# A graph attention layer: stored row blocks of the last batch built chunk by chunk, and another order of the last finishes

### What does this kernel compute?

```python
h  = maximum(layernorm(x), 0)              # x: 8 x 2048 x 256, f32
Wh = h @ W                                 # W: 256 x 256
e  = (Wh @ a1)[:, :, None] + (Wh @ a2)[:, None, :]
e  = where(e >= 0, e, 0.2 * e)
att = softmax(where(adj > 0, e, -9e15), axis=1)   # over the rows of each column; adj: 8 x 2048 x 2048
out = x + elu(att @ Wh)
```

### What was edited?

In the last batch the first two of the eight stored blocks are no longer stored blocks: their 6 matmuls per chunk are issued two steps after the chunk, into `pre`, and read once at the end by ACT. Steps after the last chunk handle the six blocks that are left, in rotation in three banks (`acc_st` and the two of `tp`). The pairs of the end are finished in another order, two blocks singly, the sum with x on DVE in place of POOL, and the transfers out are issued one step earlier, before the loads. In every batch the largest score of a chunk is kept in an added column of `prob`, so that one leaky relu treats both, and DVE makes the next mask (and the offset) before it splits v and the attention values.

```diff
...
-        prob = sb("prob", [P, 2, N], F32)
+        prob = sb("prob", [P, 2, N + 2], F32)
...
-            g, late = divmod(s + 20, 4)
+            g, late = divmod(s + 19, 4)
...
         def block_at(s):
-            n = s - 9
-            return n if 0 <= n <= LAST else None
+            n = s - 9 if s <= LAST + 1 else s - 9 + EXTRA
+            return n if 0 <= n <= LAST and kept(n) else None
+
+
+
+        EXTRA = 2
+        LAST_BATCH = CH - C
+
+        def kept(n):
+            return n < LAST_BATCH or n % G >= EXTRA
...
         def stored_bank(n):
-            return pre if n > LAST - G and n % 2 == 0 else acc_st
+            if n <= LAST - G:
+                return acc_st[:]
+            return (acc_st[:], tp[:, 0, :], tp[:, 1, :])[n % 3]
...
         ORDER = {2: [4], 3: [0], 5: [1], 7: [2], 9: [3], 11: [5], 13: [6], 15: [7]}
-        ORDER_LAST = {2: [4], 3: [0], 4: [5], 5: [1], 6: [6], 7: [2], 8: [7], 9: [3]}
+
+        ORDER_LAST = {2: [4, 0], 3: [1], 4: [5], 5: [2, 6], 6: [7, 3], 7: [8]}
...
+        def single(k):
+            b, i = finishing[k]
+            return b == B - 1 and i in (3, 8)
+
+        def width(k):
+            return FO if single(k) else 2 * FO
...
+            def load_y(step):
+                for k in finish(step):
+                    wait(sp, y_out[k % RY], 16 * (k // RY))
+                    sp.dma_start(y_buf(k), rows_of(x, k)).then_inc(x_res_in[k % RY], 16)
+
+            def send_y(step):
+                for k in finish(step):
+                    wait_for_y(sp, k)
+                    sp.dma_start(rows_of(out, k), y_buf(k)).then_inc(y_out[k % RY], 16)
...
-                for k in finish(s + 1):
-                    wait(sp, y_out[k % RY], 16 * (k // RY))
-                    sp.dma_start(y[:, k % RY], rows_of(x, k)).then_inc(x_res_in[k % RY], 16)
-                for k in finish(s - 2):
-                    wait_for_y(sp, k)
-                    sp.dma_start(rows_of(out, k), y[:, k % RY]).then_inc(y_out[k % RY], 16)
+                if s <= CH + 2:
+                    load_y(s + 1)
...
                 if n > LAST - G:
-                    if q < 2:
-                        pe.wait_ge(part_ready, firsts(n - 1))
-                    else:
-                        pe.wait_ge(z_stored, seconds(n) - 2)
+                    pe.wait_ge(part_ready, firsts(n))
+                    pe.wait_ge(scores, CH)
+                    pe.wait_ge(z_stored, seconds(n) - 3)
...
+            def extra_blocks(c):
+                pe.wait_ge(lo_stored, c + 1)
+                if c == LAST_BATCH:
+                    pe.wait_ge(v_ready, CH)
+                    pe.wait_ge(f_ready, CH)
+                p_st = stored[:, c // G % 2, c % G]
+                v_c = v[:, c % RV]
+                for q in range(EXTRA):
+                    rows = slice(q * P, (q + 1) * P)
+                    z = pre[:, q * FO:(q + 1) * FO]
+                    nc.tensor.matmul(z, p_st[:, 0, rows], v_c[:, 0, :], start=(c == LAST_BATCH and q == 0), stop=False,
+                                     skip_group_check=True)
+                    nc.tensor.matmul(z, p_st[:, 0, rows], v_c[:, 1, :], start=False, stop=False,
+                                     skip_group_check=True)
+                    last = nc.tensor.matmul(z, p_st[:, 1, rows], v_c[:, 0, :], start=False, stop=(c == LAST),
+                                            skip_group_check=True)
+                last.then_inc(extra_done, 1)
...
+                if chunk(s - 2) and s - 2 >= LAST_BATCH:
+                    extra_blocks(s - 2)
                 if n is not None:
                     store_block(n)
...
-                p = prob[:, c % 2, :]
+                p, p_top = prob[:, c % 2, 0:N], prob[:, c % 2, 0:N + 1]
                 f2 = f12[:, f2_col(c):f2_col(c) + 1]
-                nc.scalar.activation(most[:, c % R:c % R + 1], top[:, c % R:c % R + 1], ACT.Prelu, bias=f2, alpha=ALPHA
-                                     ).then_inc(most_s, 1)
-                nc.scalar.activation(p, p, ACT.Prelu, bias=f2, alpha=ALPHA).then_inc(leaky, 1)
-                act.wait_ge(most_s, c + 1)
-                nc.scalar.activation(shift[:, c % R:c % R + 1], most[:, c % R:c % R + 1], ACT.Copy, scale=-1.0
+                nc.scalar.activation(p_top, p_top, ACT.Prelu, bias=f2, alpha=ALPHA).then_inc(leaky, 1)
+                act.wait_ge(leaky, c + 1)
+                nc.scalar.activation(shift[:, c % R:c % R + 1], prob[:, c % 2, N:N + 1], ACT.Copy, scale=-1.0
                                      ).then_inc(shift_s, 1)
                 if j == 1 and b > 0:
                     take_direct(b - 1, 1)
-                act.wait_ge(leaky, c + 1)
                 act.wait_ge(shift_s, c + 1)
                 wait(act, total_s, c - R + 1)
                 nc.scalar.activation(p, p, ACT.Exp, bias=shift[:, c % R:c % R + 1],
...
+            def take_extra():
+                act.wait_ge(extra_done, C)
+                nc.scalar.activation(part[:, 0:EXTRA, :].rearrange("p m o -> p (m o)"), pre[:], ACT.Copy, scale=k_out
+                                     ).then_inc(z_extra, 1)
...
+                if s == CH + 1:
+                    take_extra()
                 for k in finish(s):
                     finish_relu(k)
+                    if s > CH:
+                        finish_exp(k)
                 if chunk(s + LEAD + 2):
                     normalise(s + LEAD + 2)
                 for k in finish(s):
-                    finish_exp(k)
+                    if s <= CH:
+                        finish_exp(k)
                 if chunk(s):
                     split_high_stored(s)
...
                 wait(dve, lo_stored, c - 1)
-                wait(dve, most_s, c - R + 1)
                 nc.vector.tensor_tensor_reduce(
-                    out=prob[:, c % 2, :], in0=tp_b, in1=f1_row[:, b % 2, :], scale=1.0, scalar=-3.0e38,
-                    op0=ALU.add, op1=ALU.max, accum_out=top[:, c % R:c % R + 1]).then_inc(scores, 1)
+                    out=prob[:, c % 2, 0:N], in0=tp_b, in1=f1_row[:, b % 2, :], scale=1.0, scalar=-3.0e38,
+                    op0=ALU.add, op1=ALU.max, accum_out=prob[:, c % 2, N:N + 1]).then_inc(scores, 1)
...
             def finish_elu(k):
                 dve.wait_ge(z_exp, k + 1)
-                nc.vector.scalar_tensor_tensor(out=elu[:, k % RE, :], in0=elu[:, k % RE, :], scalar=-1.0,
-                                               in1=h_prime(k), op0=ALU.add, op1=ALU.max).then_inc(elu_ready, 1)
+                e = elu[:, k % RE, 0:width(k)]
+                nc.vector.scalar_tensor_tensor(out=e, in0=e, scalar=-1.0, in1=h_prime(k), op0=ALU.add, op1=ALU.max
+                                               ).then_inc(elu_ready, 1)
+                if k >= summed_by_dma:
+                    dve.wait_ge(elu_ready, k + 1)
+                    dve.wait_ge(x_res_in[k % RY], 16 * (k // RY + 1))
+                    pair = y_buf(k).rearrange("p t f -> p (t f)")
+                    nc.vector.tensor_tensor(pair, pair, e, ALU.add).then_inc(y_ready, 1)
...
+                if offset_at(s) is not None and s >= 0:
+                    make_offset(offset_at(s))
+                if chunk(s + 2) and s >= 0:
+                    make_mask(s + 2)
                 if s == 0:
...
-                if chunk(s + 2) and s >= 0:
-                    make_mask(s + 2)
-                for k in finish(s - 1):
+                for k in finish(s - 1 if s <= CH + 1 else s):
                     finish_elu(k)
...
```

More of the change, by code:

```diff
@@ L95, in graph_attention @@
         minus_one = sb("minus_one", [P, 1], F32)
-        top = sb("top", [P, R], F32)
-        most = sb("most", [P, R], F32)
         shift = sb("shift", [P, R], F32)
@@ L137, in graph_attention @@
         scores = sem("scores")
-        most_s = sem("most_s")
         leaky = sem("leaky")
@@ L150, in graph_attention @@
         direct_done = sem("direct_done")
+        extra_done = sem("extra_done")
+        z_extra = sem("z_extra")
         stored_done = sem("stored_done")
@@ L244, in block_at, with done @@
         def block_at(s):
-            n = s - 9
-            return n if 0 <= n <= LAST else None
+            n = s - 9 if s <= LAST + 1 else s - 9 + EXTRA
[4 more added lines that the diff above has]
+            return n < LAST_BATCH or n % G >= EXTRA
         def first_half(n):
             return n // G % 2 == 0
+        blocks = [n for n in range(CH) if kept(n)]
+        place = {n: k for k, n in enumerate(blocks)}
+        def done(n):
+            return place[n] + 1
         def firsts(n):
-            g, q = divmod(n, G)
-            return (g + 1) // 2 * G + (q + 1 if g % 2 == 0 else 0)
+            return len([m for m in blocks if m <= n and first_half(m)])
         def seconds(n):
-            return n + 1 - firsts(n)
+            return len([m for m in blocks if m <= n and not first_half(m)])
         def stored_bank(n):
-            return pre if n > LAST - G and n % 2 == 0 else acc_st
+            if n <= LAST - G:
```

(64 more changed lines are left out.)

### Where does the old version spend its time?

One profiled execution on the slowest core, in us unless ns is written; L12 is line 12 of the kernel. 1 busy time (PEld: TensorE's weight loads), 2 busy tenths in 40 slices (PEclk: granted clock), 3 DMA queues, 4 the chain that ended last, 5 costly groups with the idle time before them and its releaser, 6 DMA issues. The chain is left out here.

```text
span 1004.4 us, 23981 instructions
## 1 busy us (share of the span) xinstructions
PE 958.5 (95%) x8988; PEld 835.2 (83%) x8988; DVE 875.3 (87%) x1261; ACT 929.5 (93%) x1472; POOL 544.0 (54%) x574
## 2 busy tenths in 40 slices
PE   8878999999999999999999999999999999999996
PEld 6656888898888888888888888888888888888886
DVE  7799988999899998899988998899988988798763
ACT  3799999999999999999999999999999999998983
POOL 5445543655545655655556565465565554555534
PEclk9999999999999999999999999999999999999999
DMA  9577657889969978888978987888996987889535
GB/s 222 89 100 116 99 100 119 153 152 161 165 115 164 166 141 157 134 160 158 168 132 137 168 156 148 140 152 152 160 168 114 163 148 125 160 116 147 96 73 168
DMA packets 199061, 142.13 MB, mean 142 GB/s; under 512 B 7329, under 2 KB 187809, under 8 KB 198946
## 3 DMA queue, kind: packets, MB, share of 16 engines
q0 software_dynamic: 140160, 81.80, 60.4%
q1 hardware_dynamic: 58786, 58.81, 19.6%
HBM read 176.16 MB, written 16.84 MB: 192 GB/s over the span
## 5 line engine op out<-in xcount | busy, mean ns | idle before, releaser
L696 DVE CUSTOM_DVE_ANT_0 prob<-tp,f_row 128x2048 f32<-128x2048 bf16 x128 | 292.1, 2282 | 10.5 <-DMA f_row<-f_scratch 10.5
L435 PE MATMUL acc_st<-v,stored 128*128 128x256 f16 x992 | 270.2, 272 | 9.2 <-ACT part L558 5.1
L437 PE MATMUL acc_st<-v,stored 128*128 128x256 f16 x992 | 270.3, 273 | 0.0
L436 PE MATMUL acc_st<-v,stored 128*128 128x256 f16 x992 | 270.3, 272 | 0.0
L530 ACT ACTIVATE prob<-prob,shift 128x2048 f32<-128x2048 f32 x128 | 256.5, 2004 | 9.9
L521 ACT ACTIVATE prob<-prob,f 128x2048 f32<-128x2048 f32 x128 | 255.6, 1997 | 0.0
L808 POOL TENSOR_TENSOR direct<-prob,inv 128x1024 f16<-128x1024 f32 x128 | 242.4, 1894 | 10.0
L802 POOL TENSOR_SCALAR small_total<-total 128x1 f32<-128x1 f32 x128 | 28.7, 224 | 401.9 <-ACT prob L530 401.9
L453 PE MATMUL acc<-v,direct 128*128 128x256 f16 x1024 | 231.4, 273 | 4.8 <-ACT z_direct L564 4.8
L455 PE MATMUL acc<-v,direct 128*128 128x256 f16 x1024 | 231.3, 273 | 0.0
L710 DVE SCALAR_TENSOR_TENSOR direct<-prob,inv,direct 128x1024 f16<-128x1024 f32 x128 | 163.1, 1274 | 23.3 <-POOL direct L808 22.3
(11 more groups left out here) (85 smaller groups left out, 1344.6 us busy)
## 6 DMA issues: line engine op xcount, KB each, us to landing
raw<-in_adj POOLq DMA_DIRECT2D x64, 1024.0 KB, 10.0
y<-in_x SPq DMA_DIRECT2D x64, 256.0 KB, 2.9
out<-y SPq DMA_DIRECT2D x64, 256.0 KB, 2.2
y<-elu POOLq DMA_DIRECT2D x56, 256.0 KB, 4.3
x_in<-in_x SPq DMA_DIRECT2D x108, 128.0 KB, 3.7
f_row<-f_scratch SPq DMA_DIRECT2D x31, 256.0 KB, 6.4
stored<-in_x SPq DMA_DIRECT2D x4, 512.0 KB, 5.9
f_scratch<-f_t SPq DMA_DIRECT2D x124, 0.5 KB
```

Source lines behind the costliest of these rows:

```text
L435: nc.tensor.matmul(bank[:, 0:FO], p_st[:, 0, rows], v_c[:, 0, :], start=(c == 0), stop=False)
L436: nc.tensor.matmul(bank[:, 0:FO], p_st[:, 0, rows], v_c[:, 1, :], start=False, stop=False)
L437: last = nc.tensor.matmul(bank[:, 0:FO], p_st[:, 1, rows], v_c[:, 0, :], start=False, stop=(c == G - 1))
L696: nc.vector.tensor_tensor_reduce(out=prob[:, c % 2, :], in0=tp_b, in1=f1_row[:, b % 2, :], scale=1.0, scalar=-3.0e38, op0=ALU.add, op1=ALU ...
```

### How long did it take before?

| | before |
|---|---|
| time, median of 3 | 1007.6 us |
| the profiled execution | 1006.23 us, its span 1004.4 us |
| PE busy | 958.5 us (95%) |
| ACT busy | 929.5 us (93%) |
| DVE busy | 875.3 us (87%) |
| POOL busy | 544.0 us (54%) |
| granted TensorE clock, 600 to 700 us | 1.00 |

### Faster or slower?

The kernel now needs 1.7% less time.

The changed kernel takes 989.69 us (median of 4 runs, 988.09 to 992.6), the kernel before on the same chip 1007.14 us (median of 4): a ratio of 0.9832, 95% interval 0.9804 to 0.986, or 17.4 us less. The profiled execution of the changed kernel spans 986.3 us against 1004.4.

A forecast was written before the change was run, and what follows sets the result against it. The prediction took PE to bound the middle, with ACT close behind, and ACT to set the pace in the last batch. Its terms, -5.2 + 0.65 + 2 - 1.5 - 0.5 = -4.5 us, gave 1003.1 us, range 998.5 to 1007.5.

The forecast's parts named there:

- PE bounds the middle, so that the steady steps can give back very little: Middle of the run: PE busy 98.64 of 100 us, no matmul removed, so steady steps give back very little.
- the merged leaky relu is worth perhaps 0.5 us: Where ACT leads: one small ACT instruction less in each step, worth perhaps 0.5 us.
- DVE absorbs the earlier mask, and the danger is PE's wait for v's low half: Steady steps: idle DVE absorbs the 0.69 us mask; otherwise 110 steps lose 0.1 us of PE each, 1014 us; slower 0.12.
- 5.2 us off the end, 0.65 us back: After the last chunk: two stored blocks of 2.62 us go, 5.2 us less; chunk 127 leaves 6 matmuls, 0.65 us.
- 2 us of the extra matmuls on the path: Last batch: net 4.6 us more PE work, part falling into PE's holes, 2 us lengthening the path.
- 1.5 us off the tail: Behind PE's last block, 7.8 us needed: single blocks and a sum on DVE shorten it by 1.5 us only.

### Why was the prediction wrong?

The forecast was 1003.1 us with a range of 998.5 to 1007.5; 989.69 us was measured, below the range, though on the side that was forecast. The main cause of the measured outcome: in the seven batches before the last, ACT set the pace of most steps and not PE, so the two small changes there, one short ACT instruction less in each step and another order of DVE's short work, gave 12.2 us of the 17.4. With these two alone the kernel took 994.56 us for 1006.78, and with the work on the last batch and the end alone 1001.89.

- **That PE bounds the middle, so that the steady steps can give back very little: this is the step that failed.** It took 98.64% PE busy for full. With the last four of the mask's 16 transposes done twice in each step, 28 us of PE work, the kernel before took only 5.0 us longer (1011.24 for 1006.2 us), and 98 of its 127 steps kept their length within 0.02 us. PE's first product with W of a step started right behind its input from ACT (`h_t`, the normalised chunk of x) in 46 of 95 steps of the middle of the kernel before. Such waits hardly show in PE's busy share, as a matmul's record is 0.27 us long and matmuls start every 0.109 us. ACT, at 97.0%, was the nearer limit. PE alone was the limit only near the end of the first batch, where the added transposes lengthened four steps by their whole 0.22 us and the missing ACT instruction shortened them by nothing.
- **That the merged leaky relu is worth perhaps 0.5 us: too low.** Alone it gave 7.8 us (999.01 for 1006.78 us). The instruction was priced only where ACT was thought to lead, in the last batch, but without it 91 of all 127 steps became shorter, by about 0.09 us each (7.51 us became 7.43).
- **That DVE absorbs the earlier mask, and the danger is PE's wait for v's low half: half right.** The danger did not come: in the step shown v's low half (what fp16 leaves of Wh) ended 0.92 us ahead of the transposes. But two things were missed. DVE's offset of the normalisation waited 0.9 us for POOL's root once in each of six batches, which held up the scores and then ACT; put a step later alone it gave 5.7 us (1000.5 for 1006.2 us). And the mask, once moved, shared its time with POOL. It grew itself, from 0.69 to 1.07 us on average, which DVE could absorb; but once in each of six batches it lay beside POOL's `inv`, one over the sum of the exps, which then took 1.07 us for 0.58, and ACT waited for that. With mask and offset moved the gain was 3.7 us. In the changed kernel this costs about 0.5 us in four of the six batches.
- **5.2 us off the end, 0.65 us back: right.** This is the term for the two stored blocks that need no longer be built after the last chunk, less the 6 matmuls that chunk leaves. From the last scores to PE's last matmul it is 4.8 us less (34.0 to 29.3 us), for a net 4.6 foretold.
- **2 us of the extra matmuls on the path: too dear.** With the changes of the last batch and the end alone, the last batch took 102.3 us from its first scores to its last, for 102.4 before. The 6 matmuls more in each step, 0.65 us, filled holes only.
- **1.5 us off the tail: wrong.** From PE's last matmul to the end it was 8.2 us and is 8.5, and 8.8 with the changes of the last batch and the end alone. The forecast had named what works against this gain, and put it too low: nine finishes share four buffers, so a load waits for an earlier transfer out. The chain of waits of the kernel after, in order of time (start us, length us):

```profile
974.01 4.74 DMA out<-y
979.15 2.41 DMA out<-y
981.58 2.05 DMA y<-in_x
```

Three transfers in a row end at 983.63, and the last sum starts at 983.72. The part of the last batch and the end came to 4.9 us alone, for the 4.0 of these terms (5.2 less 0.65 less 2, and 1.5). That they lie so near each other is luck: the 2 us too many and the 1.5 us that did not come nearly cancel.

### What carries over to other kernels?

When two engines are both above 95% busy, find the one that sets the pace by the distance between the same instruction of neighbouring steps, and by asking whether each engine's first instruction of a step starts right behind another engine's result. On PE the busy share hides gaps shorter than a matmul's record, and the weight loads' busy share shows the pace better. A small instruction in the queue of the engine that sets the pace can cost up to its start-to-start time in every step (here 0.19 us, of which 0.09 was won, since the instruction behind it now waits longer), while filling idle time on another engine (here 38 us of DVE's waits) buys nothing and can cost: work that is moved beside another engine's can lengthen that work, and what the pacing engine waits for comes later. Look for such an instruction in the step that grew, as here POOL's `inv`.

### What did the runs show of the hardware?

- A mask over 128x2048 bf16 in SBUF on DVE takes 0.69 us alone. Started while POOL multiplies 128x1024 f32 in SBUF, it seems to stand still: it took up to 2.28 us, 0.55 to 0.68 us plus the overlap. ACT showed nothing of the kind: with the mask and the offset moved, the long leaky relu and the exp never took over 2.03 us.
- The other way round it is POOL that waits: two masks of the changed kernel that started 0.22 us before the multiplication kept 0.70 us, and the multiplication took 2.22 us for 1.90. POOL's one-column `inv` (128x1) took 1.07 us for 0.58 with a mask beside it, though its record starts 0.36 us before the mask's. So the later start in the records does not always tell which of the two waits.
- A one-element leaky relu on ACT, with a record of 0.30 us, holds the queue for 0.19 us. One more element in the long one (2049 for 2048) took 2.014 us for 1.997 on average.
